# Second attention: part of the block maxima moved from VectorE to ScalarE and GpSimd

### What is the reference?

```python
qh = (q @ Wq.T + bq).reshape(B, Nq, H, D).transpose(0, 2, 1, 3)
kh = (k @ Wk.T + bk).reshape(B, Nkv, H, D).transpose(0, 2, 1, 3)
vh = (v @ Wv.T + bv).reshape(B, Nkv, H, D).transpose(0, 2, 1, 3)
attn = jax.nn.softmax(jnp.einsum('bhqd,bhkd->bhqk', qh, kh) * scale, axis=-1)
out = jnp.einsum('bhqk,bhkd->bhqd', attn, vh)
```

### What was edited?

Jobs 20, 33 and 46 of the 52 of a unit leave VectorE's list, which makes 49 slots a unit. Their products, 512 keys wide, are put into the ring of three banks ahead of score tiles 12, 23 and 34. ScalarE copies the two banks to SBUF (`away`), and GpSimd folds 512 columns to 32 in four steps; each step halves the width with a subtraction, a clamp at zero (`min` with 3e38, `max` with 0) and an addition. VectorE reduces the three remaining 32-column blocks at the end of the unit. The weighing is done over all 512 queries every second slot instead of over 256 in every slot, and the 51 score tiles are spread over the 49 slots, so that two slots carry two tiles.

```diff
@@ -1358,7 +1358,9 @@
     UNITS = HP * QH
     PIECES = 13
     PN = -(-NK // PIECES)
-    JOBS = QT * PIECES
+    AWAY, AWAY_BEFORE, LEFT = (20, 33, 46), (12, 23, 34), 32
+    DVE_JOBS = [job for job in range(QT * PIECES) if job not in AWAY]
+    JOBS = len(DVE_JOBS)
     SLOTS = JOBS
     TURN_AT, SCORES_AT = 4, 7
     QB_BEFORE = SLOTS + TURN_AT - SCORES_AT
...
@@ -1367,8 +1369,7 @@
     BATCHES = -(-KT // 2)
     SB, PB, ACC = 3, 7, 7
     M_BANK = SB
-    HALF = BANK // 2
-    assert KT < SLOTS and QB_BEFORE <= KT - 1 and 2 * (BATCHES - 1) + LAG >= SLOTS and LAG % 2 == 0
+    assert QB_BEFORE <= KT - 1 and LAG % 2 == 0 and max(AWAY_BEFORE) < QB_BEFORE - TURN_AT
...
         rtotal = sb("x_rtotal", [P, QT, 2])
+        away = g["prefetched"].chunk[:, :, :, :].rearrange("p h n d -> p h (n d)")
+        above = sb("x_above", [P, 2, BANK // 2])
...
         def ring_start(u):
-            return 1 + sum(2 * KT + has_output(v) + has_qa(v) + has_qb(v) for v in range(u))
+            return 1 + sum(2 * KT + has_output(v) + has_qa(v) + has_qb(v) + 2 * has_away(v) * len(AWAY)
+                           for v in range(u))
...
+        def away_at(u, i, h):
+            return score_at(u - 1, AWAY_BEFORE[i], 0) - 2 + h
 
...
+            def fold_away(u, i):
+
+                pool.wait_ge(ring_done, away_at(u, i, 1) + 1)
+                wait(pool, max_ready, u)
+                n = BANK // 2
+                while n >= LEFT:
+                    link(nc.gpsimd.tensor_tensor(above[:, :, 0:n], away[:, :, n:2 * n], away[:, :, 0:n], ALU.subtract))
+                    link(nc.gpsimd.tensor_scalar(above[:, :, 0:n], above[:, :, 0:n], -LOWEST, 0.0, ALU.min, ALU.max))
+                    if n > LEFT:
+                        link(nc.gpsimd.tensor_tensor(away[:, :, 0:n], away[:, :, 0:n], above[:, :, 0:n], ALU.add))
+                    n //= 2
+                nc.gpsimd.tensor_tensor(most[:, :, i, :], away[:, :, 0:LEFT], above[:, :, 0:LEFT], ALU.add
+                                        ).then_inc(away_folded, 1)
+
             for u in range(UNITS):
                 split_maxima(u)
                 if u >= 2:
                     sum_output(u - 2)
+                if u + 1 < UNITS:
+                    for i in range(len(AWAY)):
+                        fold_away(u + 1, i)
...
-            def product(u, job, h):
-
+            def product(bank, u, job, h, n):
                 t, j = job // PIECES, job % PIECES
                 half = slice(SLOT * h, SLOT * h + SLOT)
-                n = (u - 1) * JOBS + job
-                if h == 1:
-                    if job == 0 and u == 1:
-                        pe.wait_ge(first_kept, 1)
-                    if job == 0 and u > 1:
-                        pe.wait_ge(ring_done, qa_at(u) + 1)
-                    wait(pe, piece_maxed, n - 1)
-                k0 = min(j * PN, NK - PN)
-                mm = pe.matmul(ps[M_BANK + 2 * (n % 2) + h][:, 0:PN], qa[half, u % 2, t * P:(t + 1) * P],
-                               kT[half, pair_of(u), k0:k0 + PN], start=True, stop=True)
-                if h == 0:
-                    mm.then_inc(piece_ready, 1)
+                k0 = min(j * PN, NK - n)
+                return pe.matmul(bank[:, 0:n], qa[half, u % 2, t * P:(t + 1) * P],
+                                 kT[half, pair_of(u), k0:k0 + n], start=True, stop=True)
+
+            def products(u, at):
+
+                n = (u - 1) * JOBS + at
+                if at == 0 and u == 1:
+                    pe.wait_ge(first_kept, 1)
+                if at == 0 and u > 1:
+                    pe.wait_ge(ring_done, qa_at(u) + 1)
+                wait(pe, piece_maxed, n - 1)
+                product(ps[M_BANK + 2 * (n % 2) + 1], u, DVE_JOBS[at], 1, PN)
+                product(ps[M_BANK + 2 * (n % 2)], u, DVE_JOBS[at], 0, PN).then_inc(piece_ready, 1)
+
+            def away_products(u, i):
+                for h in range(2):
+                    product(free(away_at(u, i, h)), u, AWAY[i], h, BANK).then_inc(ring_ready, 1)
 
...
-            for slot in range(UNITS * SLOTS + SCORES_AT + LAG):
-                mu, job = slot // SLOTS + 1, slot % SLOTS
-                su, kt = (slot - SCORES_AT) // SLOTS, (slot - SCORES_AT) % SLOTS
-                scored = 0 <= su < UNITS and kt < KT
-                if scored and has_output(su) and kt == O_BEFORE:
-                    turn_output(su - 1)
-                if scored and has_qa(su) and kt == QA_BEFORE:
-                    turn_pair(su + 2, free(qa_at(su + 2)), ring_ready)
-                if scored and has_qb(su) and kt == QB_BEFORE:
-                    pe.wait_ge(max_split, su + 2)
-                    turn_pair(su + 1, free(qb_at(su + 1)), ring_ready)
-                if mu < UNITS:
-                    for h in (1, 0):
-                        product(mu, job, h)
-                if scored:
-                    for h in range(2):
-                        score(su, kt, h)
-                behind = slot - SCORES_AT - LAG
-                if behind >= 0:
-                    wu, step = behind // SLOTS, behind % SLOTS
-                    if step // 2 < BATCHES - 1:
-                        weigh(wu, step // 2, HALF * (step % 2), HALF)
-                    elif step % 2 == 0:
-                        weigh(wu, step // 2, 0, BANK)
+            def weigh_behind(tile):
+                if tile < 0:
+                    return
+                u, step = divmod(tile, KT)
+                if step % 2 == 0 and step < KT - 1:
+                    weigh(u, step // 2, 0, BANK)
+                if step == KT - 2:
+                    weigh(u, BATCHES - 1, 0, BANK)
+
+            def scores(u, kt):
+                if has_output(u) and kt == O_BEFORE:
+                    turn_output(u - 1)
+                if has_qa(u) and kt == QA_BEFORE:
+                    turn_pair(u + 2, free(qa_at(u + 2)), ring_ready)
+                if has_away(u) and kt in AWAY_BEFORE:
+                    away_products(u + 1, AWAY_BEFORE.index(kt))
+                if has_qb(u) and kt == QB_BEFORE:
+                    pe.wait_ge(max_split, u + 2)
+                    turn_pair(u + 1, free(qb_at(u + 1)), ring_ready)
+                for h in range(2):
+                    score(u, kt, h)
+                weigh_behind(u * KT + kt - LAG)
+
+            for slot in range(UNITS * SLOTS + SCORES_AT):
+                if slot < (UNITS - 1) * SLOTS:
+                    products(slot // SLOTS + 1, slot % SLOTS)
+                if slot >= SCORES_AT:
+                    u, at = divmod(slot - SCORES_AT, SLOTS)
+                    for kt in range(at * KT // SLOTS, (at + 1) * KT // SLOTS):
+                        scores(u, kt)
+            for tile in range(UNITS * KT - LAG, UNITS * KT):
+                weigh_behind(tile)
             turn_output(UNITS - 1)
...
+            def keep_away(u, i):
+                wait(act, away_folded, (u - 1) * len(AWAY) + i)
+                for h in range(2):
+                    item = away_at(u, i, h)
+                    act.wait_ge(ring_ready, item + 1)
+                    nc.scalar.activation(away[:, h, :], bank_of(item)[:, :], ACT.Copy).then_inc(ring_done, 1)
+
             keep_queries(qb_at(0), qb[:, 0, :])
...
+            for job in AWAY:
+                for v in range(2):
+                    link.add(nc.vector.memset(cmax[:, v, job // PIECES, job % PIECES, :], LOWEST))
+            link.sync()
             OUTPUT_AT = SCORES_AT + O_BEFORE + 6
             for u in range(1, UNITS):
                 wait(dve, max_ready, u - 1)
-                for job in range(JOBS):
-                    n = (u - 1) * JOBS + job
+                for at, job in enumerate(DVE_JOBS):
+                    n = (u - 1) * JOBS + at
                     dve.wait_ge(piece_ready, n + 1)
                     nc.vector.tensor_reduce(cmax[:, u % 2, job // PIECES, job % PIECES, :],
                                             big[:, M_BANK + 2 * (n % 2):M_BANK + 2 * (n % 2) + 2, 0:PN], AX_X,
                                             ALU.max).then_inc(piece_maxed, 1)
-                    if job == OUTPUT_AT and u >= 3:
+                    if at == OUTPUT_AT and u >= 3:
                         outputs(u - 3)
+                dve.wait_ge(away_folded, u * len(AWAY))
+                for i, job in enumerate(AWAY):
+                    nc.vector.tensor_reduce(cmax[:, u % 2, job // PIECES, job % PIECES, :], most[:, :, i, :], AX_X,
+                                            ALU.max).then_inc(away_maxed, 1)
                 dve.wait_ge(piece_maxed, u * JOBS)
+                dve.wait_ge(away_maxed, u * len(AWAY))
                 dve.wait_ge(max_split, u)
                 nc.vector.tensor_reduce(nmax[:, :].rearrange("p (t h) -> p t h", h=2),
                                         cmax[:, u % 2, :, :, :].rearrange("p t j h -> p t h j"), AX_X, ALU.max,
```

(16 more changed lines are left out.)

### Where does the old version spend its time?

How to read it: one execution, slowest core, us unless ns; L and a number is a source line. 1 busy time by engine, 2 the same in 40 slices (tenths; PEclk the granted TensorE clock), 3 DMA queues, 4 the chain that set the end, 5 groups by cost and what they waited for, 6 DMA issues and landing times. The chain is left out here.

```text
span 1553.9 us, 31556 instructions
## 1 busy us (share of the span) xinstructions
PE 1421.9 (92%) x12549; PEld 611.4 (39%) x12549; DVE 1236.6 (80%) x1683; ACT 1074.0 (69%) x1888; POOL 80.9 (5%) x158
## 2 busy tenths in 40 slices
PE   7999999599756689999999999999999999999956
PEld 3667768344544422222222222322222222223224
DVE  5666565644657699999999999999999999998035
ACT  1312111222445459999999999999999999999931
POOL 0000000300122400000000000000000000000010
PEclk9999999699989979999999999999999999999976
DMA  7822400011000010000000000000000000000000
GB/s 243 281 85 89 165 0 1 27 35 47 26 22 24 0 21 1 2 2 1 1 2 1 1 1 2 1 1 1 1 2 1 2 1 2 2 2 1 2 1 14
DMA packets 31740, 43.51 MB, mean 28 GB/s; under 512 B 4469, under 2 KB 27834, under 8 KB 30714
## 3 DMA queue, kind: packets, MB, share of 16 engines
q1 hardware_dynamic: 31610, 41.69, 8.0%
HBM read 41.16 MB, written 0.52 MB: 27 GB/s over the span
## 5 line engine op out<-in xcount | busy, mean ns | idle before, releaser
L1616 ACT ACTIVATE x_probs<-banks 128x512 f32<-128x512 f32 (+1 forms) x1632 | 876.3, 630 | 30.1 <-PE banks L1517 24.6
L1658 DVE TENSOR_REDUCE x_cmax<-banks 128x2 f32<-128x986 f32 x780 | 859.4, 1176 | 11.4 <-PE banks L1532 9.9
L1550 PE MATMUL banks<-x_probs,v_nat 128*9 128x256 f32 x6464 | 511.4, 383 | 2.9 <-ACT x_probs L1616 0.9
L1517 PE MATMUL banks<-x_qb,kT 64*128 64x512 bf16 (+1 forms) x1632 | 323.9, 379 | 3.7 <-ACT x_probs L1616 3.7
L1532 PE MATMUL banks<-kT,x_qa 64*128 64x493 bf16 x1560 | 300.5, 382 | 6.0 <-DVE x_cmax L1658 5.3
L1532 PEld LDWEIGHTS banks<-kT,x_qa 64*128 64x128 bf16 x1560 | 75.1, 93 | 338.5 <-DVE x_cmax L1658 264.3
L1517 PEld LDWEIGHTS banks<-x_qb,kT 64*128 64x128 bf16 (+1 forms) x1632 | 144.1, 94 | 99.9 <-ACT x_probs L1616 45.2
L1550 PEld LDWEIGHTS banks<-x_probs,v_nat 128*9 128x9 f32 x6464 | 96.9, 88 | 206.5 <-issue 180.1
L496 ACT ACTIVATE a_pr<-a_ms,a_nmax 128x6404 f32<-128x6404 f32 x8 | 45.1, 5643 | 148.4 <-DVE a_nmax L393 148.4
L420 DVE COPY a_pT<-banks 128x512 f32<-128x512 f32 (+1 forms) x104 | 69.0, 670 | 57.7 <-PE banks L305 57.7
L326 PE MATMUL banks<-a_pT,a_ctx 128*128 128x128 f32 (+1 forms) x816 | 109.7, 278 | 4.7 <-DVE a_pT L420 4.7
(11 more groups left out here) (235 smaller groups left out, 924.9 us busy)
## 6 DMA issues: line engine op xcount, KB each, us to landing
a_ms<-in_fside_1xSxS_dram SPq DMA_DIRECT2D x6, 3202.0 KB, 10.4
a_ms<-in_fside_1xSxS_dram SPq DMA_DIRECT2D x10, 512.0 KB, 4.4
a_chunk<-in_ctx_dram SPq DMA_DIRECT2D x12, 256.0 KB, 3.6
p_chunk<-in_ctx_dram SPq DMA_DIRECT2D x12, 256.0 KB, 2.8
a_ms<-in_fside_1xSxS_dram SPq DMA_DIRECT2D x1, 1154.0 KB, 7.9
m_w<-in_L_ffn_w_gate_dram SPq DMA_DIRECT2D x16, 64.0 KB, 1.8
m_w<-in_L_ffn_w_up_dram SPq DMA_DIRECT2D x16, 64.0 KB, 1.9
m_w<-in_L_ffn_w_down_dram SPq DMA_DIRECT2D x16, 64.0 KB, 1.9
```

The source lines that it names most:

```text
L1517: pe.matmul(bank[0:rows, :], kT[half, pair_of(u), kt * P:kt * P + rows], qb[half, u % 2, :], start=True, stop=True).then_inc(ring_ready, 1)
L1550: mm = pe.matmul(ps[ACC][at:at + HD + 1, first:first + n], vn[0:rows, kt, 2 * pair_of(u) + h, :], probs[0:rows, (u * KT + kt) % PB, h, fir ...
L1616: nc.scalar.activation(probs[0:rows, tile % PB, h, :], bank_of(item)[0:rows, :], ACT.Exp).then_inc(ring_done, 1)
L1658: nc.vector.tensor_reduce(cmax[:, u % 2, job // PIECES, job % PIECES, :], big[:, M_BANK + 2 * (n % 2):M_BANK + 2 * (n % 2) + 2, 0:PN], AX_ ...
```

### How long did it take before?

| | before |
|---|---|
| median of 3 runs | 1555.5 us |
| profiled execution, its own time | 1555.71 us |
| span of its trace | 1553.9 us |
| TensorE busy | 1421.9 us (92%) |
| VectorE busy | 1236.6 us (80%) |
| ScalarE busy | 1074.0 us (69%) |
| GpSimd busy | 80.9 us (5%) |
| mean granted TensorE clock | 0.964 of full speed |

### What was predicted before the run?

The prediction took VectorE to bound the kernel: 3.27 us removed and 0.8 us added per unit, 15 x 2.5 = 37 us off 1555.5, gave 1518 us, range 1505 to 1540.

### Faster or slower?

Change in run time: +11.5%.

| | before | after |
|---|---|---|
| median | 1555.28 us (4 runs) | 1734.57 us (4 runs) |
| ratio, 95% interval | | 1.1154 [1.1129, 1.1178] |
| profiled execution, its own time | 1555.71 us | 1739.03 us |
| span of its trace | 1553.9 us | 1737.2 us |
| VectorE busy | 1236.6 us | 1235.6 us |

The change costs 179 us. VectorE's reductions run from 554.7 to 1430.0 us in the trace of before and from 557.0 to 1606.1 us in that of after: 875.3 us for 780 of them became 1049.1 us for 735, so a unit went from 58.4 to 69.9 us. That is 174 of the 183 us by which the two spans differ: nearly all of the cost is in the fifteen units that have maxima.

The account below looks back on a forecast made before the run.

Parts of the forecast that it names:

- So a double one, every second slot, fits two slots: TensorE's main loop: weighing starts 0.52 us into a slot with 0.57 us left, so a double one fits two slots.
- VectorE bounds the stage: Main loop: VectorE, busy 39.46 and 39.73 of 40 us, sets the 1.09 us slot; ScalarE can do an item in 0.47.
- all of it on the path: Three of 52 VectorE slots removed per unit, 3.27 us, in 15 units 49 us, all counted as path time.
- The 0.44 us of idle time ahead of TensorE's weight load: Main-loop slot: TensorE was said to end each 1.09 us slot by waiting 0.44 us for VectorE's maximum.
- ScalarE at 0.47 us an item and 111 items a unit: ScalarE per unit: 102 exponentials, 3 small copies and 6 added copies make 52.2 us, under the unit's 54.2.
- 0.8 us on a whole unit for all additions to VectorE: VectorE per unit: three reductions of 64 elements, a wait on the fold and short starvations, estimated at 0.8 us.
- A unit of 52 slots takes 56.7 us now: Unit length before the change, 56.7 us; the prediction had it fall to 54.2 us.
- about 7.5 us: GpSimd fold: eight two-operand passes 5.1 us, four one-operand at most half that; hides within some 12 us between folds.
- The way to a slower kernel that was named: Folds over 13 us make ScalarE's copy and VectorE's unit end wait, some 4 us a unit: 1566 us; slower 0.09.

### Why was the prediction wrong?

The main cause of the measured outcome is the wide weighing, that is, the product with the values done over all 512 queries in every second slot, on top of a ring of only three PSUM banks, which TensorE fills with scores and ScalarE empties in order. With the wide weighing alone put into the kernel before, it took 1695.4 us instead of 1555.8; with the weighing in halves put back into the kernel after, 1605.5 us instead of 1734.6. The weighing over 512 queries keeps TensorE for 0.98 us, in which no score is made; ScalarE empties the ring and idles 0.52 us. Then four score halves (a score product of one head, one bank each) are due before the next weighing, three fit, and the fourth waits for an exponential. A pair of slots takes 2.58 us instead of 2.18. For all pairs that would be 24.5 x 0.40 = 9.8 us a unit and 147 us in 15 units, an estimate above the 129 and 140 us measured by taking the wide weighing out and putting it in.

Two more runs tell the order of the items and the banks from the mere length of the weighing. With the same work and only the weighing moved between the two scores of its slot, a pair took 2.37 us and the kernel 1665.9 us, 69 us less. With the wide weighing in the kernel before, five banks, and only one of the two products for the maxima, a pair took 2.19 us and the kernel 1548.1 us. This last run changed two things: the product that is gone had kept the first score back by 0.21 us in each pair, so about half of the 147 us gained may be its own, by the lengths of the steps. That three banks are the whole reason is therefore not shown. The Trainium skill, "Perfetto Trace Analysis", section "Optimization Strategy", says that the same gap repeating on the engine that should be saturated can mean too little SBUF or PSUM for the next tile. The trace agrees: VectorE, full before, has a gap of 0.31 us in every steady pair of the kernel after, and is full again, 39.61 of 40 us, in the run with five banks.

Point by point:

- "So a double one, every second slot, fits two slots": this step failed first. It compared the weighing's length with TensorE's time in two slots and left out the ring. The length was no trouble: 0.98 us for a double one against 2 x 0.55 for two halves. What failed is the evenness of the supply: ScalarE has to get two items per 1.09 us, and in the kernel after the three banks were empty 0.52 us before the next score came.
- "VectorE bounds the stage", so that three slots fewer were worth 49 us, "all of it on the path": this premise was wrong as well. With VectorE's reductions cut to half their width and nothing else changed, the kernel took 1545.3 us, 10 us less. With three jobs a unit simply left out, and halves kept, it took 1549.5 us, 6 us less. With the reductions cut, TensorE needed 0.22 + 0.31 + 0.55 = 1.08 us a slot, beside the 1.09 us of a slot before. The 0.44 us of idle time ahead of TensorE's weight load was read as TensorE's waiting for VectorE. It stays 0.43 us where VectorE no longer holds anything up, while the weighing before it runs, so it was no slack. In the window of the kernel before in which VectorE was busy 39.46 of 40 us, TensorE was busy 39.55, and that was passed over.
- ScalarE at 0.47 us an item and 111 items a unit, under the unit's length: the rate held, 84 items in 40 us in the last unit of the kernel after, but the copies cost by where they stand. A pair of products moved off VectorE (an away pair), put into the ring ahead of a score pair, asks four items of three banks. With halves put back and the away pairs kept the kernel took 1605.5 us, with the three jobs left out 1549.5 us: 56 us, 1.24 us for each of 45 away points or 3.7 us a unit, where the prediction had put 0.8 us on a whole unit for all additions to VectorE. That run takes out the products, copies, folds and small reductions together; that the ring is what costs rests on one away point of the trace, where TensorE waits twice for a bank and loses 1.14 us.
- "A unit of 52 slots takes 56.7 us now": VectorE's reductions in the kernel before give 875.3 / 15 = 58.4 us, so 1.7 us a unit lay outside the slots that were counted. It did not decide the outcome.
- A fold on GpSimd of "about 7.5 us" that hides: it hides, and takes a little longer. From 1003.96 to 1012.02 us it takes 8.1 us, GpSimd then waits 7.5 us for ScalarE's next copy, and VectorE is never idle ahead of the reductions of the folded blocks. The way to a slower kernel that was named, folds that are waited for, is not how it came to be slower.

The parts nearly add up: the wide weighing alone costs 140 us and the change without it 50 us, 190 in all, beside 179 us for both at once. Why both at once cost 11 us less was not pursued. Whether a ring of five is worth anything to the full change was not tried, nor was relief of TensorE and VectorE at once.

### What carries over to other kernels?

When two engines show 99% of a window busy, a change that relieves one may gain next to nothing until the other is relieved too, here 10 us for 338 us of VectorE's work: build the slot from start-to-start distances on each engine, and do not count idle time ahead of a weight load as TensorE's slack. When steps are merged into longer ones, ask how long the pause is for every other consumer of the same engine, and whether the buffers between them bridge it: the same wide weighing cost 140 us over three banks, and nothing over five with one product fewer in each slot. Work moved into an in-order ring can cost by its place there, a burst of four over three banks, more than by its throughput.

### What did the runs show of the hardware?

VectorE's small product with two SBUF operands (L1695, 128x64) took 225 ns in the kernel before and a median of 1317 ns after, where it runs beside a fold:

```profile
1074.06 1.04 PE L1586 MATMUL banks<-x_probs,v_nat 128*9 128x512 f32 x8
...
1074.26 1.31 POOL L1502 TENSOR_TENSOR x_above<-p_chunk 128x512 f32<-128x512 f32 x1 [26.64 <-ACT p_chunk L1668]
1074.33 1.32 DVE L1695 TENSOR_TENSOR o_nat<-x_osum,x_rtotal 128x64 f32<-128x64 f32 x1
...
1075.58 2.26 DVE L1715 TENSOR_REDUCE x_cmax<-banks 128x2 f32<-128x986 f32 x2
...
1076.64 1.05 PE L1586 MATMUL banks<-x_probs,v_nat 128*9 128x512 f32 x8
```

It starts just behind GpSimd's subtraction and lasts until that is over. With the weighing in halves and the folds kept, the same instruction had a median of 226 ns; in the place looked at, it started at 1013.07 us, 0.11 us ahead of the fold. The reductions out of PSUM kept their length, a mean of 1179 ns beside 1176 ns before. By the Trainium skill, "GPSIMD Engine Reference", section "1. Specifications", GpSimd shares its SBUF interfaces with VectorE and contends with VectorE instructions that have two SBUF inputs; the 1317 ns agree. It is once a unit, about 1.1 us, and the chain hides it: the weighings around it, at 1074.06 and 1076.64 us, are 2.58 us apart as elsewhere.

GpSimd's subtraction of 128x512 took 1300 ns in the folds, where another subtraction of that size in the kernel before took 1155 ns; why is open.
